# Transposed activations of the routing loop: 32 transposes of 128 x 128 from on-chip memory per tile, or 8 of 512 x 128 from device memory

## The edit

In each tile the four normalised subtiles are first written to a scratch array in device memory (`scr_xn`, two tiles in turn, 1 MB each). When all four writes have landed, the tile is read back by 8 transposing DMAs, each of 512 tokens by 128 features, in place of 32 transposing DMAs of 128 by 128 from `xnb`. The wait for the previous tile's product moves behind the writes. The semaphore of the transposes becomes two, used in turn.

```diff
+    scr_xn = nc.dram_tensor("scr_xn", [2, 512, 1024], BF16)
...
-                xt0 = X['xt']
-                xt_w = lambda m: xt0 + 512 * (m + 1)
+                xtB = [X['xt0'], X['xt1']]
+                s0B = X['s0']
+                xt_w = lambda m: xtB[m % 2] + 128 * (m // 2 + 1)
...
-                            if m >= 1:
-                                s.wait_ge(spe, t_h(m - 1, 3))
+                            if m >= 2:
+                                s.wait_ge(sxtp[m % 2],
+                                          xtB[m % 2] + 128 * (m // 2))
                             for st in range(4):
                                 if own_f(m):
                                     s.wait_ge(sac, a_copy(m, st))
                                 else:
                                     s.wait_ge(sdv, v_apply(m, st))
-                                xb = xnbs(m, st)
-                                for cc in range(8):
-                                    s.dma_start(
-                                        out=xnTs[:, cc * 512 + st * 128:
-                                                 cc * 512 + (st + 1) * 128],
-                                        in_=xb[:, cc * 128:(cc + 1) * 128],
-                                        transpose=True).then_inc(sxt, 16)
-                                    X['xt'] += 16
+                                dmx(s, bass.AP(scr_xn,
+                                               ((m % 2) * 512
+                                                + st * 128) * 1024,
+                                               [[1024, 128], [1, 1024]]),
+                                    xnbs(m, st), ss0, 's0')
+                            if m >= 1:
+                                s.wait_ge(spe, t_h(m - 1, 3))
+                            s.wait_ge(ss0, s0B + 64 * (m + 1))
+                            for cc in range(8):
+                                s.dma_start(
+                                    out=xnTs[:, cc * 512:(cc + 1) * 512],
+                                    in_=bass.AP(scr_xn,
+                                                (m % 2) * 512 * 1024
+                                                + cc * 128,
+                                                [[1024, 512], [1, 128]]),
+                                    transpose=True).then_inc(
+                                        sxtp[m % 2], 16)
+                                X['xt%d' % (m % 2)] += 16
...
-                            t.wait_ge(sxt, xt_w(mt))
+                            t.wait_ge(sxtp[mt % 2], xt_w(mt))
```

More of the change, by code:

```diff
@@ L148, in build_nc @@
         sfq = E(nc.semaphore("sfq"))
-        sxt = E(nc.semaphore("sxt"))
+        sxt0 = E(nc.semaphore("sxt0")); sxt1 = E(nc.semaphore("sxt1"))
+        sxtp = [sxt0, sxt1]
         sx = [sx0, sx1]; swc = [swc0, swc1]; sfc = [sfc0, sfc1]
@@ L156, in build_nc @@
                  ss=0, k0=0, k1=0, k2=0, k3=0, ob0=0, ob1=0, ob2=0, ob3=0, al0=0,
-                 al1=0, fq=0, xt=0)
+                 al1=0, fq=0, xt0=0, xt1=0)
         ALPHA = E(nc.sbuf_tensor("ALPHA", [128, 1024], BF16))
```

## The program it belongs to

```python
xn = _layernorm(x, axis=-1)                        # x: (2, 8192, 1024)
s = attn(xn, ...)                                  # linear attention over heads, then an MLP
g = silu(ffn(xn, ...))                             # slot memory, below
return x + s * g

# ffn, the part computed in the loop at hand, S = slot_init for all tokens:
ctx = concat([xn, slot_mean], -1)
h = gelu(ctx @ w1 + b1)                            # (8192, 2048) @ (2048, 512)
route_logits = (h @ w2 + b2) / (abs(tau) + 0.1)    # 64 slots
alpha = softmax over the top 8 of 64, else 0
slot_input = einsum('bts,btd->bsd', alpha, xn)
denom = alpha.sum(1) + 1e-8
```

## Baseline

| | before |
|---|---|
| time, median of 2 runs | 2943.41 us (2930.91 to 2955.92) |
| profiled execution: its time | 2941.04 us |
| its span, slowest core | 2939.5 us |
| PE busy | 1170.1 us (40%) |
| DVE busy | 534.0 us (18%) |
| ACT busy | 438.7 us (15%) |
| DMA bytes moved | 200.46 MB |

### Profiler output for the unedited kernel

The page is one execution under the profiler, slowest core; times in us unless marked ns, Lnnn a source line. Parts: engine busy times, 40 slices in busy tenths (PEclk is TensorE's granted clock), DMA queues, the critical chain, the costliest instruction groups (busy, mean ns, idle before and its releaser), DMA issues. The chain is left out here.

```text
span 2939.5 us, 18143 instructions; the slowest of 8 cores (2879.3 to 2939.5 us)
## 1 busy us (share of the span) xinstructions
PE 1170.1 (40%) x5796; PEld 521.2 (18%) x5796; DVE 534.0 (18%) x1213; ACT 438.7 (15%) x684; POOL 122.3 (4%) x139
## 2 busy tenths in 40 slices
PE   0011121222211111333244564736320977858596
PEld 0000000010100000111022222322210433324242
DVE  0211111111122110002022323223213012030101
ACT  0011111111111111100010010101002314142331
POOL 1000000000000000000100000000021010100000
PEclk9965555556665555665576786858665997979798
DMA  9211111111111210372325152332479093864818
GB/s 168 47 44 43 43 43 44 45 43 43 43 43 44 70 22 20 56 118 49 57 57 97 53 107 63 79 65 81 78 118 154 5 105 92 80 121 47 125 17 99
DMA packets 423345, 200.46 MB, mean 68 GB/s; under 512 B 387091, under 2 KB 391316, under 8 KB 423252
## 3 DMA queue, kind: packets, MB, share of 16 engines
q0 software_dynamic: 182144, 72.72, 22.0%
q1 hardware_dynamic: 241108, 126.58, 16.7%
HBM read 204.81 MB, written 33.56 MB: 81 GB/s over the span
## 5 line engine op out<-in xcount | busy, mean ns | idle before, releaser
L675 PE MATMUL pM<-xnTs,w1ab 128*128 128x512 bf16 x512 | 147.7, 455 | 880.7 <-DMA xnTs<-xnb 877.4
L675 PEld LDWEIGHTS pM<-xnTs,w1ab 128*128 128x128 bf16 x512 | 55.9, 113 | 968.6 <-issue 933.9
L535 DVE BATCH_NORM_STATS2 ST<-xld 128x6 f32<-128x512 f32 x64 | 43.6, 681 | 756.3 <-ACTq L192 755.8
L1971 PE MATMUL pMa<-h2T,fcwb 128*128 128x512 bf16 x512 | 127.3, 394 | 20.2 <-ACTq L192 20.2
L1988 PE MATMUL pPa<-g1F,pjcb 128*128 128x512 bf16 x512 | 119.6, 394 | 16.4 <-DMA pjcb<-pjw 11.7
L1971 PE MATMUL pMb<-h2T,fcwb 128*128 128x512 bf16 x512 | 122.4, 382 | 0.0
L1988 PE MATMUL pPb<-g1F,pjcb 128*128 128x512 bf16 x512 | 117.4, 389 | 7.6 <-DMA pjcb<-pjw 7.6
L757 ACT ACT_TABLE_LOAD x16 | 20.5, 1283 | 668.0 <-PE pM L675 668.0
L1908 DVE TENSOR_TENSOR y1t<-pTf,y1t 128x512 f32<-128x512 f32 x32 | 22.1, 692 | 526.7 <-PE pTf L2002 526.7
L1571 ACT ACT_TABLE_LOAD x4 | 5.1, 1283 | 507.6 <-PE pBig L1524 507.6
L1829 POOL DMA_DIRECT2D pjcb<-pjw x32 | 53.6, 1676 | 616.7 <-PE pPa L1988 488.0
(11 more groups left out here) (257 smaller groups left out, 1548.7 us busy)
## 6 DMA issues: line engine op xcount, KB each, us to landing
xld<-x8k SPq DMA_DIRECT2D x64, 512.0 KB, 7.0
pjcb<-pjw POOLq DMA_DIRECT2D x32, 1024.0 KB, 10.9
xnTs<-xnb SPq DMA_TRANSPOSE x512, 2.3
scr_qk<-tmb SPq DMA_DIRECT2D x16, 512.0 KB, 3.0
y1scr<-XN SPq DMA_DIRECT2D x4, 2048.0 KB, 6.6
y1t<-y1scr SPq DMA_DIRECT2D x4, 2048.0 KB, 11.4
fcwb<-fcw POOLq DMA_DIRECT2D x32, 256.0 KB, 19.7
xre<-x8k SPq DMA_DIRECT2D x16, 512.0 KB, 13.1
```

Of the source, the lines that this page charges most:

```text
L535: v.bn_stats(ST[:, SB[st]:SB[st] + 6], xslot(mt, st)[:, 0:512])
L675: i = t.matmul(dstp[:, 0:512], w1ab[:, cc * 512 + ch * 128: cc * 512 + (ch + 1) * 128], xnTs[:, cc * 512:(cc + 1) * 512], start=(cc == 0), ...
L1971: i = t.matmul(dstp[:, :], fcwb[:, m * 1024 + cc * 128: m * 1024 + (cc + 1) * 128], h2T[:, cc * 512:(cc + 1) * 512], start=(cc == 0), stop ...
```

## Expected

The prediction took the loop's serial chain, with TensorE idle for transposes, as the bound. Writes (9 us), eight transposes (13 us) and landing (2.3 us) replace 41.2 us a turn: 2943 - 272 = 2671 us, predicted 2670, range 2590 to 2770 us.

## Measured

Faster: a run takes 11.7% less time than it did.

| | before | after |
|---|---|---|
| time, median | 2952.62 us (10 runs) | 2605.83 us (11 runs) |
| ratio, 95% interval | | 0.883 [0.8794, 0.8865] |
| profiled execution: its time | 2941.04 us | 2605.05 us |
| its span, slowest core | 2939.5 us (core 3) | 2603.4 us (core 6) |
| TensorE's wait for the transposes, 16 tiles | 877.4 us | 538.5 us |

The kernel became 11.7% faster, 347 us by the medians. In the page of after, these lines answer to the earlier trace rows: a costliest group and two DMA issues (number, KB each, us from issue to landing).

What follows compares the result with a forecast made beforehand.

Steps and rivals of the forecast that it cites:

- The main cause: In the loop TensorE waits for transposes, 877.4 us over 16 tiles; issuing 32 on SyncE takes 39.85 us a turn.
- All of the gain on the path: Loop: every microsecond saved shortens the kernel, 272 us over 16 turns, as nothing else is ready earlier; later stages unchanged.
- Nine us for the writes behind the x loads: Each turn: four writes queue behind the x loads on the same queue and are down 9 us after 615.78.
- 1.6 us for a transpose of four blocks: Each turn: issue cost on a line between 1.25 us for one block and 5.26 for 32; 13 us for eight.
- 2.3 us for the last landing: End of each turn's transposes: the eighth one lands in 2.3 us, then the product starts.
- 17 us a turn, 272 us in all: Loop: the product starts near 640 instead of 657.01, saving about 17 us a turn, 272 us over 16.
- Rows 2 KB apart at 5.3 us a transpose, so 3135 us: Slower case, each turn: eight strided transposes take 42 us, writes add 9 us; about 3135 us; chance 0.06 slower by over 2%.

## Looking back

### Why the prediction was right, and what it mis-sized

**The main cause holds.** The forecast was 2670 us; the kernel took 2605.83 us, and the kernel before 2952.62 us. In each of the 16 tiles of the routing loop TensorE waits for the tile's transposes, and SyncE issues them one after another. A transposing DMA cost SyncE about 1.25 us, whether it held one 128 x 128 block or four, so 8 of them held it for 10.25 us in a tile where 32 had held it for 39.85 us. The writes to device memory gave 9.8 us of that back. With the changed kernel's detour through device memory kept but 32 transposes of 128 x 128 again, the kernel took 3071.98 us, and with 16 of 256 x 128 it took 2739.52 us. With the kernel before, its source on-chip and no writes, but eight blocks in each of 4 DMAs per tile, it took 2435.89 us. The number of DMAs makes the gain, not the source: on one and the same core a block of 128 x 128 took the same median time from on-chip memory (kernel before) and from device memory, 1.23 us on core 6 and 1.20 us on core 3.

The Trainium skill, page "DMA: Bandwidth & Descriptors", section "Rules for kernel authors", says to coalesce many small transfers, since those under 64 KB pay mostly overhead. The runs agree on the coalescing but show no step at 64 KB: on core 6, transposes of 32, 64, 128 and 256 KB took SyncE medians of 1.23, 1.24, 1.26 and 1.29 us.

**All of the gain on the path: right.** The prediction said that nothing else is ready earlier and that the stages behind the loop are unchanged. TensorE's wait for the transposes fell by 338.9 us, from 877.4 to 538.5 us, the last tile's product started 338.5 us earlier, and what follows it took 1749 us, before 1747 us.

**Nine us for the writes behind the x loads: right, in size and mechanism.** The prediction let the four writes of a tile queue behind SyncE's loads of x for the tile after next (the x loads), 9 us until they are down. They took 9.8 us (560.99 to 570.76) in the turn shown. With the x loads issued behind the transposes a write landed in a median of 2.0 instead of 7.4 us, and the kernel took 2494.76 us. What the prediction didn't say is that SyncE's program order costs as much again ahead of the queue: the x loads waited for the whole tile to be normalised, and the first subtile's write, ready earlier, stood behind them. In that run the first write went out 0.9 instead of 5.7 us after normalisation started, and the first transpose followed it by 4.9 instead of 9.8 us.

**1.6 us for a transpose of four blocks: this step failed in size.** The prediction drew a line from 1.25 us for one block to 5.26 us for 32 and read 1.6 us off it, 13 us for eight. Measured were 1.26 us, and 10.25 us for eight: 2.75 us less in each tile, 44 us over 16. From one block to eight the cost rose by 0.06 us on one core, so the line between the two ends doesn't describe it. That the transpose of 32 blocks takes 5.26 us is perhaps the pace of its data, 1 MB at 199 GB/s. One trace points that way: with four transposes of eight blocks a tile, the 1 MB of the last tile took 5.36 us to issue, and from 668 to 673 us the DMA engines moved 194 GB/s and were busy all the time. No run tested it.

**2.3 us for the last landing: right in size, partly by luck.** The product started 2.1 us after the eighth transpose was issued. But the 2.3 us, from issue to landing, hold part of the last DMA's issue, which the 13 us held already: before, the product came 1.4 us after the last issue. The wider transposes land later, 2.8 us after their issue, and that made up for it.

**17 us a turn, 272 us in all: too little.** A turn is the time from one tile's product with `w1` to the next; over the 16 tiles 338.5 us were saved. Besides the 44 us of the mis-sized term, two kinds of tile gained more than the turn that the prediction was read from. In three of the core's own tiles, the second to the fourth, ScalarE's copies come 6.5 us after the x loads are issued, so the writes hardly wait for them, and the first transpose follows the first write by 5.7 us: the turns to these tiles gained 22.4 us each. The last two tiles have no x loads ahead of their writes, and their turns gained 23.5 us each. About 7 us are left in small differences of the turns, half of them in the turn to the fifth tile, and no run explains these. All the larger errors went the same way, towards a forecast that is too slow.

**Rows 2 KB apart at 5.3 us a transpose, so 3135 us: it didn't come.** This was the prediction's way to a slower kernel. These transposes took 1.26 us.

### What to carry to other kernels

Count the DMAs, not the bytes, where a queue's issue stands on the path: if many equal DMAs fill the gap back to back while the DMA engines are mostly idle (busy 11% of the time while 32 small transposes from device memory were issued), put more into each, and look for the widest form that the source allows before adding a detour to get it. Here the gain didn't need the detour through device memory: with four transposes of 128 x 1024 from on-chip memory the kernel was another 170 us faster. Put a transfer that the next step waits for ahead of a prefetch in program order: with the x loads moved behind the writes and transposes the changed kernel took 111 us less, since neither the loads' bytes nor the semaphore that they wait for stood before the writes any longer.

### What the runs showed of the hardware that was not expected

SyncE's time for a transposing DMA is nearly flat from 32 KB to 256 KB: on core 6 a median of 1.23 us for one 128 x 128 block and 1.29 us for eight. It differs a little by core: in all six kernels the medians of cores 1, 3, 5 and 7 lie 0.02 to 0.03 us below those of cores 0, 2, 4 and 6, for one block 1.20 and 1.23 us, from on-chip and from device memory. So medians of different cores are not to be compared where hundredths count.

At eight blocks the DMA engines are full as well. While SyncE issued, they were busy 11% of the time with one block in each DMA (25 GB/s), 40% with four (90 GB/s), both from device memory, and with eight from on-chip memory, once the first blocks moved, all of the time (194 GB/s from 668 to 673 us, in the last tile).

Right behind 2 MB of x loads on the same queue, four transposes of eight blocks held SyncE for 8.7 to 10.1 us instead of 5.4 to 5.8 us, one of them for up to 5.06 us. SyncE's issue time then probably contains waiting for the queue, which the traces don't show as a wait; the 32 small transposes of the kernel before, behind the same loads, took at most 3.06 us for one on any core.
